# Node updates in pieces inside the edge loop of a graph layer with a mixture of experts

## The diff under test

The update block is gone. Its work for the first 22 node tiles stands inside the edge loop, a pair of tiles over two turns of eight steps; three tiles are left for behind the loop. The square root is replaced by Newton steps on VectorE, normalising moves to ScalarE, and the score product takes the columns as weights. To make room, `psE` and `psW` have one buffer instead of two, and the ring of gathered rows 4 instead of 7. The sum of `x` and `s` is taken by GpSimd in the node block and stored as `base_d`; the edge harmonics are loaded once. The node block no longer waits for its stores at its end, GpSimd does so ahead of the gathers. If an edge of a later step could still fall on an updated tile, a further round is run. The low weights of the shared expert are computed at the start of the shared block. In the routed block the gathers of a later tile are issued ahead of the wait for a scatter-add.

```diff
 # node block, GpSimd and ScalarE
+            def base_of(g):
+                for j in range(GROUP):
...
+                    pool.tensor_tensor(s_row[:, 0:MUL], s_row[:, 0:MUL], x_row[:, 0:MUL], ALU.add)
...
-            act.wait_ge(h_out, 16 * NG)
 # edge block
-    RING = 7
+    RING = 4
-        psE = [pb(f"psE{i}") for i in range(2)]
-        psW = [ctx.enter_context(nc.psum_tensor(f"psW{i}", [P, C, 4, MUL], F32)) for i in range(2)]
+        psE = pb("psE")
+        psW = ctx.enter_context(nc.psum_tensor("psW", [P, C, 4, MUL], F32))
 # edge block, ScalarE
+            def turn_of(r, k, q, done=None, at_work=None):
+                j = k * ITER + q
...
+                    silu(r, j + 2, q % 2)
...
+                    scale_hot(r, j + 1, (q + 1) % 2)
+                if done is not None and q == 4:
+                    normalize(r, done)
+                if done is not None and q == 5:
+                    copy_columns(r, done)
+                if done is not None and q == 7:
+                    copy_logits(r, done)
+                if at_work is not None and q == 4:
+                    copy_sums(r, at_work * PAIR)
+                if at_work is not None and q == 6:
+                    copy_sums(r, at_work * PAIR + 1)
 # edge block, VectorE
+            def turn_of(r, k, q, done=None, at_work=None):
+                j = k * ITER + q
...
+                    add_y(r, j - 2, q % 2)
...
+                    one_hot(r, j + 1, (q + 1) % 2)
+                if done is not None and q == 1:
+                    graph_result(r, done, 1)
+                if done is not None and q in (2, 3, 4):
+                    variance(r, done, q - 2)
+                if at_work is not None and q == 7:
+                    graph_result(r, at_work, 0)
+                products(r, k, j, q)
+                if done is not None and q == 7:
+                    low(r, done)
 # edge block, TensorE
             def radial(r, j, p):
 
                 pe.wait_ge(silu_done, r * T + j + 1 + 2)
-                pe.wait_ge(prod_done, (r * T + j) * 2 + 2 * RING - 2)
+                pe.wait_ge(prod_done, (r * T + j) * 2 + 2 * RING)
+            def turn_of(r, k, q, done=None, at_work=None):
+                j = k * ITER + q
...
+                    hidden(r, k + (q + 2) // ITER, (q + 2) % ITER)
...
+                    radial(r, j + 1, (q + 1) % 2)
+                segment(r, j, q % 2)
+                if done is not None and q == 5:
+                    turn_x(r, done)
+                if done is not None and q == 6:
+                    score(r, done)
+                if at_work is not None and q == 3:
+                    pe.wait_ge(y_in, 32 * (r * IN_LOOP + at_work + 1))
+                    turn(r, at_work * PAIR, y_st[:, 0:2, :])
+                if at_work is not None and q == 5:
+                    mix(r, at_work * PAIR)
+                    turn(r, at_work * PAIR + 1, y_st[:, 2:4, :])
+                if at_work is not None and q == 7:
+                    mix(r, at_work * PAIR + 1)
 # shared block, VectorE and TensorE
+            for n in range(4):
+                low_weights(n)
             shift()
+                if isinstance(g, int) and i % 4 == 0:
+                    pe.wait_ge(wlo_first, i // 4 + 1)
 # routed block, GpSimd
-            with pool.Fori(1, all_but_two) as d:
+            with pool.Fori(1, all_but_three) as d:
+                rows_of(within(d + 4, TILES + 1))
                 landed(d - 1, 1)
-                rows_of(within(d + 4, TILES + 1))
                 add(d, 0)
                 landed(d, 0)
                 add(d, 1)
```

More of the change, by code:

```diff
@@ L31 @@
 BLOCKS = NPAD // SPAN
+ITER = 8
+PAIR = 2
 TOK = 256
@@ L385, in _ @@
             act.sem_inc(s_ready, 2)
+            for q in range(2):
+                act.sem_inc(h_out[q], 16)
             copy_columns(0, 0, 0)
@@ L466, in edge_block @@
         low_row = sb("low_row", [1, T], I32)
-        e_st = [sb(f"e_st{i}", [2 * NB, PART]) for i in range(2)]
-        sh_st = [sb(f"sh_st{i}", [P, 4 * C]) for i in range(2)]
+        e_st = [sb(f"e_st{i}", [2 * NB, CHUNK, PART]) for i in range(2)]
         hid = [sb(f"hid{i}", [P, PART]) for i in range(2)]
[L470 to L473, removed]
+        assert RING * C * FEAT == WW
+        rows = [wlo0[:, C * FEAT * i:C * FEAT * (i + 1)].bitcast(F32).rearrange("p (c a u) -> p c a u", c=C, a=4)
+                for i in range(RING)]
         prod = [sb(f"prod{i}", [P, C, 8, MUL]) for i in range(2)]
@@ new lines, in edge_block, with parts @@
+        xT_ready, hi_done, lo_done = sem("u_xT_ready"), sem("u_hi_done"), sem("u_lo_done")
+        scored, logits_out = sem("u_scored"), sem("u_logits_out")
+        rows_out, rows_free, cols_out, cols_free = (sem(n) for n in ("u_rows_out", "u_rows_free", "u_cols_out",
+                                                                     "u_cols_free"))
+        u_go = sem("u_go")
+        block = ctx.enter_context(nc.Block())
+        LAST = ITERS - 1
+        def parts(p):
+            return MOST if isinstance(p, int) and p == LAST else PAIR
@@ L498, in _, with place @@
+        def place(p):
+            base = PAIR if isinstance(p, int) and p == LAST else 0
+            return xnew_all[:, base:base + parts(p), :], xn_all[:, base:base + parts(p), :]
         @block.sync
         def _(sp):
[L500 to L517, removed]
+            def e_load(r, c, b):
+                steps = T - (CHUNKS - 1) * CHUNK if isinstance(c, int) and c == CHUNKS - 1 else CHUNK
+                first_edge = c * (CHUNK * STEP) if isinstance(c, int) else sp.snap(c * (CHUNK * STEP))
+                if isinstance(c, int) and c < 2:
+                    sp.wait_ge(hid_done, r * T + ITER)
+                else:
+                    sp.wait_ge(hid_done, r * T + c * CHUNK + CHUNK)
+                sp.sem_inc(u_go, 1)
+                for half in range(2):
+                    sp.dma_start(e_st[b][NB * half:NB * (half + 1), 0:steps, :],
+                                 ele_t[:, at(first_edge, steps * STEP)].rearrange(
+                                     "b (t h e) -> b t h e", t=steps, h=2)[:, :, half, :]).then_inc(e_in[b], 16)
@@ new lines, in fetch_y @@
+            def fetch_y(r, k, p):
+                first = sp.snap(p * (2 * PAIR)) if not isinstance(p, int) else p * 2 * PAIR
+                tile = sp.snap(p * PAIR) if not isinstance(p, int) else p * PAIR
+                sp.wait_ge(turned, r * NT + p * PAIR + 1)
+                sp.sem_inc(u_go, 1)
+                sp.wait_ge(y_done, r * T + k * ITER + 1 + 2)
+                sp.sem_inc(u_go, 1)
+                sp.dma_start(y_st[:], y_sb[:, at(first, 2 * PAIR), :]).then_inc(y_in, 16)
+                sp.wait_ge(xnew_done, r * NT + p * PAIR + 1)
+                sp.sem_inc(u_go, 1)
+                sp.dma_start(x_st[:], base_d.rearrange("(t p) f -> p t f", p=P)[:, at(tile, PAIR), :]).then_inc(y_in, 16)
@@ new lines, in store_rows @@
+            def store_rows(r, p):
+                n = parts(p)
+                first = sp.snap(p * PAIR) if not isinstance(p, int) else p * PAIR
+                sp.wait_ge(xn_done, r * (LAST + 1) + p + 1)
+                sp.sem_inc(u_go, 1)
+                xnew, xn = place(p)
+                for src, dst in ((xnew, xnew_d), (xn, xn_d)):
+                    sp.dma_start(dst[0:NPAD, :].rearrange("(t p) f -> p t f", p=P)[:, at(first, n), :], src[:, 0:n, :]
+                                 ).then_inc(rows_out, 16)
@@ new lines, in rows_stored, with store_cols @@
+            def rows_stored(r, p):
+                sp.wait_ge(rows_out, 32 * (r * (LAST + 1) + p + 1))
+                sp.sem_inc(rows_free, 1)
+            def store_cols(r, p):
+                n = parts(p)
+                first = sp.snap(p * (PAIR * P)) if not isinstance(p, int) else p * PAIR * P
+                sp.wait_ge(lo_done, r * (LAST + 1) + p + 2)
+                sp.sem_inc(u_go, 1)
+                for h, part in enumerate((xhi, xlo)):
+                    sp.dma_start(xT_d[h, :, :, at(first, n * P)], part[:, :, 0:n * P].bitcast(F32)).then_inc(cols_out, 16)
@@ L519, in _ @@
+            sp.wait_ge(row_in[2], 16 * C)
             load_w1(sp, raw, v["w1"], 0, w_in)
             load_w2(sp, raw, v["w2"], 0, w_in)
-            sp.wait_ge(z_out, 16 * 3)
-            sp.wait_ge(w_in, 32)
+            sp.dma_start(x_end[:], base_d.rearrange("(t p) f -> p t f", p=P)[:, NT - MOST:, :]).then_inc(x_end_in, 16)
+            with sp.Fori(0, R) as r:
+                e_load(r, 2, 0)
+                e_load(r, 3, 1)
+                e_load(r, 4, 0)
+                fetch_y(r, 1, 0)
+                e_load(r, 5, 1)
+                with sp.Fori(2, ITERS - 1) as k:
+                    fetch_y(r, k, k - 1)
+                    e_load(r, k * 2 + 2, 0)
+                    store_rows(r, k - 2)
+                    rows_stored(r, k - 2)
+                    e_load(r, k * 2 + 3, 1)
+                    store_cols(r, k - 2)
+                    cols_stored(r, k - 2)
```

(198 more changed lines are left out.)

601 lines of the change are left out of this document (253 added, 348 removed).

## What the kernel has to compute

```python
# graph part, on h = layernorm(x)
s0, s1 = x0 @ W_sc0 * z, einsum(x1, W_sc1) * z
h0, h1 = x0 @ W_lin1_0 * z, einsum(x1, W_lin1_1) * z
w = silu(edge_attr_8 @ fc_w0) @ fc_w1              # 50000 x 256
xs0, xs1 = h0[edge_src], h1[edge_src]              # gathers
mid0 = concat([wA * xs0 * sh0, wD * (xs1 . sh1)])
mid1 = concat([(wB * xs0) sh1, wC * xs1 * sh0])
y0, y1 = segment_sum(mid0, edge_dst), segment_sum(mid1, edge_dst)
o0, o1 = y0 @ W_lin2_0 * z, einsum(y1, W_lin2_1) * z
x = x + concat([c_s * s0 + c_x * o0, c_s * s1 + c_x * o1])
# expert part, on layernorm(x)
shared = gelu(xn @ W1s + b1s) @ W2s + b2s
mask = top-2 of softmax(xn @ Wr), normalised       # 8 experts
routed = sum_e mask_e * (gelu(xn @ W1p[e] + b1p[e]) @ W2p[e] + b2p[e])
x = x + shared + routed
```

## Where the time went without the edit

| what | value |
|---|---|
| median of 3 runs | 1230.52 us (1230.43 to 1232.03) |
| profiled execution | 1231.6 us, span 1229.6 us |
| busy over the span: PE / DVE / ACT / POOL | 86% / 61% / 59% / 50% |
| 300 to 510 us (edge steps): PE / DVE / ACT / POOL busy | 188.7 / 147.4 / 176.8 / 159.1 us |
| 565 to 580 us (start of the update): PE busy, granted clock | 6.7 us, 0.68 |
| 640 to 660 us (end of the update): PE busy, granted clock | 15.3 us, 0.72 |
| 900 to 1230 us (routed stage): PE / POOL busy | 269.7 / 135.1 us |
| chain that ended last: DMA into `out_rows` | 19% of the span |

### One profiled run, no edit

One profiled execution on the slowest core, in us unless ns is written; L12 is line 12 of the kernel. 1 busy time (PEld: TensorE's weight loads), 2 busy tenths in 40 slices (PEclk: granted clock), 3 DMA queues, 4 the chain that ended last, 5 costly groups with the idle time before them and its releaser, 6 DMA issues. The chain is left out here.

```text
span 1229.6 us, 30947 instructions
## 1 busy us (share of the span) xinstructions
PE 1057.9 (86%) x8929; PEld 928.0 (75%) x8929; DVE 753.6 (61%) x1842; ACT 728.0 (59%) x2353; POOL 614.9 (50%) x645
## 2 busy tenths in 40 slices
PE   3789889889988999885888999979999998899952
PEld 2567777777767777774667999979999898789952
DVE  6567666777777766663776754445755765566522
ACT  3778888888888888882567444434444444243320
POOL 4077777777777777770000355323443444444432
PEclk9979999999999999997997999979999999899985
DMA  4233333333334433344446332132433443332212
GB/s 155 100 108 108 108 111 107 109 110 107 111 108 109 110 108 111 108 130 150 156 172 215 98 117 86 55 119 67 112 67 80 113 106 72 73 74 44 40 30 22
DMA packets 91911, 125.57 MB, mean 102 GB/s; under 512 B 29278, under 2 KB 70670, under 8 KB 91712
## 3 DMA queue, kind: packets, MB, share of 16 engines
q0 software_dynamic: 31792, 67.29, 22.3%
q1 hardware_dynamic: 56128, 54.01, 14.3%
q10 hardware_dynamic: 3920, 3.41, 0.8%
HBM read 98.30 MB, written 26.36 MB: 101 GB/s over the span
## 5 line engine op out<-in xcount | busy, mean ns | idle before, releaser
L568 ACT ACTIVATE hots<-hot,sh_st 128x64 f32<-128x64 f32 x1568 | 385.0, 334 | 0.2 <-issue 0.2
L711 PE MATMUL psY<-prod,hots 128*64 128x128 f32 x2352 | 280.8, 277 | 0.0
L707 PE MATMUL psY<-prod,hots 128*64 128x256 f32 x784 | 221.7, 403 | 51.4 <-DVE prod L615 51.4
L711 PEld LDWEIGHTS psY<-prod,hots 128*64 128x64 f32 x2352 | 257.3, 138 | 0.0
L543 POOL DMA_INDIRECT x_wlo<-h_tab,src_sb x224 | 214.2, 956 | 70.1 <-issue 70.1
L1737 ACT ACTIVATE q_hf<-q_psA,x_b 128x256 f32<-128x256 f32 x232 | 110.3, 475 | 224.8 <-PE q_psA L1282 221.5
L543 POOL DMA_INDIRECT rows<-h_tab,src_sb x168 | 161.0, 959 | 51.2 <-issue 51.2
L1873 PE MATMUL q_psB<-x_whi,q_hhi 128*128 128x256 f32 x464 | 136.2, 293 | 27.4 <-DVE q_hlo L1785 20.4
L1682 POOL DMA_INDIRECT out_rows<-q_ob,q_index x58 | 98.5, 1698 | 114.4 <-DMA out_rows<-q_ob,q_index 66.9
L707 PEld LDWEIGHTS psY<-prod,hots 128*64 128x64 f32 x784 | 83.4, 136 | 90.3 <-DVE prod L615 89.3
L1282 PE MATMUL q_psA<-q_xhi,x_whi 128*128 x464 | 134.5, 290 | 17.9 <-DVE q_xlo L1775 17.9
(11 more groups left out here) (212 smaller groups left out, 2248.6 us busy)
## 6 DMA issues: line engine op xcount, KB each, us to landing
x_raw<-in_w SPq DMA_DIRECT2D x18, 1024.0 KB, 5.7
x_wlo<-h_tab,src_sb POOLq DMA_INDIRECT x224
x_sb<-in_x SPq DMA_DIRECT2D x5, 640.0 KB, 5.5
h_tab<-x_sb ACTq DMA_DIRECT2D x5, 640.0 KB, 3.2
u_x<-in_x SPq DMA_DIRECT2D x5, 640.0 KB, 7.3
xnew_d<-u_x SPq DMA_DIRECT2D x5, 640.0 KB, 3.4
xn_d<-u_xn SPq DMA_DIRECT2D x5, 640.0 KB, 4.9
s_xnew<-xnew_d SPq DMA_DIRECT2D x5, 640.0 KB, 5.9
```

What stands on the lines that cost most here:

```text
L568: ins = nc.scalar.activation(hots[p][:, c, n, :], hot[p][:, c, :], ACT.Copy, scale=sh_st[p][:, 4 * c + n:4 * c + n + 1])
L707: nc.tensor.matmul(psY[p][0:SPAN, 0:FEAT], hots[p][:, c, 0, :], prod[p][:, c, 0:4, :].rearrange("p a u -> p (a u)"), start=(c == 0), stop= ...
L711: ins = nc.tensor.matmul(side[:, k::3 - k, :][:, 0:2, :], hots[p][:, c, k + 1, :], prod[p][:, c, 4::k + 1, :][:, 0:2, :], start=(c == 0 an ...
```

## Forecast, written ahead of the run

GpSimd's gathers were taken to pace the old edge loop, alternating TensorE and VectorE the new one, and TensorE the new routed stage. Terms: +38 - 66 - 20 = -48 us, so 1183 us, range 1150 to 1213.

## On the chip

The edit saved 7.5% of the run time.

The changed kernel takes 1138.9 us (1136.66 to 1139.94, four runs) against 1230.5 us: ratio 0.925, 95% interval 0.9235 to 0.9267. That is 92 us less, where 48 were forecast. The profiled executions span 1137.1 and 1229.6 us, so they show the difference whole.

What follows compares the result with a forecast made beforehand.

Steps and rivals of the forecast that it cites:

- the update stage: Between last segment sums and first shared product: 93 us before, about 27 us left, so 66 us removed.
- the edge loop: Edge loop with 22 of 25 tiles' updates inside: 5.4 us a step, 98 steps growing by about 38 us.
- the tail: Behind the last turned routed tile: no change forecast, 0 us.
- TensorE's added work: Edge loop: 55 us of TensorE work over 96 steps, 0.6 us a step on about 4.5, taking it past the gathers.
- stalls: Edge loop: TensorE and VectorE alternate, so pieces add up in their steps; estimate 5.4 us a step.
- the lost second buffer of the radial products: Edge loop: radial products follow the previous step's products, VectorE's small operations come ahead of its products; no separate size.
- GpSimd's gathers set the pace: Edge loop before the change: VectorE waits for gathered rows, four gathers making a step of 5.03 us.
- The routed stage: Routed tiles: gathers issued first run under the landing; about 0.7 us gained on each of 28 tiles, near 20 us.
- the chain of adds: Routed stage, through GpSimd: some 12.8 us a tile falls to about 9.5 us, after which TensorE binds.
- TensorE's part: Routed stage: 16 pieces of 0.71 us and a transpose make 12.0 us a tile, which then binds.
- The node stage: Node block: stores awaited later save some 2 us; sums on GpSimd and more transfers cost as much.

## Afterwards

### Why the prediction was right on the update stage and wrong on the edge loop and the tail

**Main cause.** The update of the nodes stood by itself between the last segment sum and the first product of the shared expert, 92.3 us long. 22 of 25 tiles moved into the edge loop, and 24.2 us are left there: 68.1 us of the 92 gained. The forecast of 66 us was close. The loop (from the first gather to the last segment sum) took them for 4 us, from 504.9 to 509.0. That is shown by the runs: with the same work of the 22 tiles run behind the loop, the loop took 503.8 us, and the kernel 1280.0 instead of 1138.9 us.

**The loop: the step that failed.** The forecast was a step of 5.4 us in place of 5.03 and 38 us for the loop (98 such differences are 36). It has two terms: TensorE's added work, and stalls because TensorE and VectorE wait for each other's pieces in turn.
- TensorE's work was estimated at 4.5 + 0.6 = 5.1 us a step. It came to 5.02, and the step to 5.10 us. This term was right.
- The stalls, 0.3 us a step and so about 30 us of the 38, were added to every step, as though each late piece held the whole loop. They did not come. TensorE waits 5.6 us in 400, under 0.1 us a step; before, it waited 40.6 us. VectorE waited over 120 us of 400 for gathered rows before, and 5.1 us now: its chains of small operations went into that time. The step with the longest chain shows how little reaches TensorE, in VectorE's timeline of the changed kernel (start us, us, instruction, idle before)

```profile
331.57 0.16 DVE L965 TENSOR_TENSOR u_square<-u_square,u_minus 128x2 f32<-128x2 f32 x1
332.07 0.96 DVE L893 TENSOR_TENSOR prod<-psW,x_wlo 128x768 f32<-128x768 f32 x1 [0.34 <-DVE u_square L965]
```

and in TensorE's:

```profile
329.48 1.13 PE L1070 MATMUL psW<-fc_w,hid 64*128 64x256 f32 x8
...
334.55 1.14 PE L1070 MATMUL psW<-fc_w,hid 64*128 64x256 f32 x8 [0.54 <-DVE prod L897]
```

  The radial products were ready at 330.6 us, the chain held VectorE to 332.1, and TensorE lost 0.54 us by it. Such a wait came nine times in these 400 us, about once in eight steps. That TensorE's segment sums of the step before fill the rest is read from this one stretch and not tested by itself.
- Nor is a cost of the lost second buffer of the radial products seen: with nothing but a step's radial products made to wait for VectorE's products of the step before, the loop of the kernel before took 505.7 us instead of 504.9, since 40 us of TensorE's waiting only changed its place. With the update work in the loop this was not tested by itself.

What the forecast overlooked is that both engines had idle time for the stalls to fall into. That GpSimd's gathers set the pace was read rightly: with one gather in four left out the loop before fell from 504.9 to 447.2 us, and TensorE was then busy 399.1 of 400 us. The Trainium skill, in "Perfetto Trace Analysis", section "What 'DMA-bound' means", names a solid track of transfers on the issuing engine as one form of being bound by DMA. The trace agrees only in part: GpSimd's track is full to 303 of 400 us, with 0.95 us for each gather and 0.30 us between two in which it waits for nothing. The changed kernel with one gather in four left out kept its 508.9 us: there TensorE limits as well, and the loop has no room for more pieces.

**The routed stage: near in size, wrong in its parts.** The forecast was 20 us by gathers that run under the landing of an add, and nothing behind the last tile. 31 us came: 17.8 between the first and the last turned tile (a tile whose gathered rows TensorE has transposed) and 13.2 behind the last. With only the order put back the changed kernel lost 12.9 us, so the order is worth 13, not 20. The 13.2 us of the tail were put at nothing: the kernel before issued two gathered tiles more than it adds, the changed one issues one more, and for the last of them GpSimd waited 12.4 us with the adds of three tiles behind it in its queue. Leaving only that gather out took the kernel before from 1231.6 to 1215.4 us and the tail from 40.4 to 28.2 us.

Nor does the chain of adds fall out of the way as forecast, at 9.5 us a tile under TensorE's 12.0. VectorE begins a tile's output only when the adds of the tile before have landed: in 300 us it waits 93.3 us for that (99.8 before), and the next add goes out 2.4 us after the landing. Three first adds of a tile in a row were issued 13.1 and 11.4 us apart. TensorE's part was well sized: it was busy 343.3 us over 29 tiles, 11.8 each, of the 12.7 us that a tile took (13.3 before). The chain that ended last runs through both, from 742 us on 48.6% in the adds' transfers and 17.5% in TensorE's products (54.4% and 6.3% in the kernel before, from 804 us on); which of the two would set the pace alone was not isolated.

About 5 of the 17.8 us are not accounted for by the order. With the old order the stretch between the turned tiles took 380.5 us in the changed kernel and 385.3 to 391.3 us in the kernel before and its variants. Profiles with equal routed code differ by 4 to 6 us (363.6 to 367.5 us with the new order, 385.3 to 391.3 with the old one), so this may be spread; its cause was not isolated.

**An add costs more than its mark.** In the timeline a scatter-add is mostly 1.6 us, in the chain it is 3.8 us until it lands (the median of the kernel before; 4.1 us in the changed one), and the chain is what spaces the adds. The Trainium skill, in "Perfetto Trace Analysis", section "Summary: the profiler window per engine type", says that the mark of a transfer issued by GpSimd ends when its descriptors are written and leaves out the movement of data; the trace agrees with its 1.6 and 3.8 us. The forecast used the 3.8.

**The node stage** cost 1.9 us instead of nothing. The first gather starts at 63.4 to 64.0 us in every profile with the new node stage and at 60.7 to 61.7 us in every one with the old; which of its edits does it was not isolated.

### What to carry to other kernels

Pieces that wait mostly on latency cost little here between the steps of a loop that another engine paced. To price them, compare each engine's total work per turn with the pacing engine's; add stalls step by step only where the profile shows no waiting that they can fill. The share of busy time does not tell which engine paces: in the loop before, GpSimd did with 303 of 400 us, while TensorE had 359 and ScalarE 337. To learn it, take some of an engine's work away: one gather in four gave 58 us in one kernel and nothing in the other. Where two chains meet, as the adds and the products of the routed stage, look for the buffer that ties them before calling one of them hidden. And follow the last turn of a software-pipelined loop: a prefetch that nobody uses is harmless only if nothing stands behind its wait.

### What the runs showed of the hardware that was not expected

With the pieces run behind the loop, TensorE was busy 72.9 of 148 us and its mean granted clock was 0.65, between its levels of 1.2 GHz (0.5) and 2.4 GHz (1.0); a mixing product took 355 ns on average. The same pieces between the edge steps ran at 1.00, with TensorE busy 394.4 of 400 us, and the product took 277 ns. What this is worth of the 148 us was not measured; in the update stage of the kernel before, where TensorE was busy 71.4 of 92.3 us, the mean clock was 0.89.
